# The expert's first bias as a one-row matmul, and one relu for two chunks

**Profile.** The page is one execution under the profiler, slowest core; times in us unless marked ns, Lnnn a source line. Parts: engine busy times, 40 slices in busy tenths (PEclk is TensorE's granted clock), DMA queues, the critical chain, the costliest instruction groups (busy, mean ns, idle before and its releaser), DMA issues.

```text
span 886.4 us, 13632 instructions
## 1 busy us (share of the span) xinstructions
PE 615.0 (69%) x3255; PEld 313.8 (35%) x3255; DVE 815.3 (92%) x1161; ACT 790.1 (89%) x1868; POOL 185.8 (21%) x243
## 2 busy tenths in 40 slices
PE   5666999999984557666576666756667576666764
PEld 4565887788762112112121221212112121121211
DVE  6754999999997699999999999999999999999996
ACT  3773887787787699999999999999999999999997
POOL 4412544544551210101101011010110101101010
PEclk9987999999997555555555555555555555555555
DMA  6000104131254100000000000000000000000000
GB/s 172 1 1 1 28 16 62 27 52 24 44 63 57 42 10 15 6 21 0 21 12 9 21 0 21 12 9 21 0 21 12 9 21 0 21 12 9 21 0 6
DMA packets 58995, 19.84 MB, mean 22 GB/s; under 512 B 48987, under 2 KB 58592, under 8 KB 58848
## 3 DMA queue, kind: packets, MB, share of 16 engines
q1 hardware_dynamic: 58976, 19.62, 11.2%
HBM read 13.84 MB, written 5.77 MB: 22 GB/s over the span
## 4 chain that ended last, share of the span: by engine, by line
ACT 49%; issue 29%; PE 10%; DVE 8%; DMA 1%; SPq 1%; ACTq 1%; POOL 1%; DVEq 0%; POOLq 0%
ACT ps L582 33%; ACT sp L564 9%; DVE lnm L859 5%; PE ps L1186 2%; PE ps L1157 2%; PE ps L1169 2%; ACT xkT L672 2%; PE ps L1208 1%; PE ps L1138 1%; ACT pTs L479 1%; DVE yTs L731 1%; ACT vs L479 1%; DVE st L703 1%; DMA scr_k<-parts 1%; ACT parts L645 1%
## 5 line engine op out<-in xcount | busy, mean ns | idle before, releaser
L859 DVE TENSOR_REDUCE lnm<-ps 128x1024 f32 (+1 forms) x512 | 586.5, 1212 | 12.4 <-PE ps L1208 12.4
L582 ACT ACTIVATE ps<-ps,lnm 128x1024 f32<-128x1024 f32 x512 | 557.6, 1091 | 5.5 <-DVE lnm L859 2.1
L1208 PE MATMUL ps<-kst,qst 48*128 48x512 bf16 x1024 | 302.0, 603 | 173.5 <-ACT ps L582 172.9
L1208 PEld LDWEIGHTS ps<-kst,qst 48*128 48x128 bf16 x1024 | 52.0, 101 | 404.2 <-ACT ps L582 376.7
L582 ACT ACTIVATION_READ_ACCUMULATOR ps<-ps,lnm (+1 forms) x512 | 102.3, 200 | 0.0
L448 POOL TENSOR_TENSOR fT<-fT,lnm 128x32 f32<-128x32 f32 x16 | 3.9, 246 | 465.2 <-ACT ps L582 465.2
L564 ACT ACTIVATE sp<-sp,z 128x128 f32<-128x128 f32 x256 | 99.0, 395 | 1.9 <-DVE z L838 1.7
L409 POOL TENSOR_TENSOR sp<-sp,z 128x512 f32<-128x512 f32 x64 | 65.2, 1041 | 117.3 <-DVE z L847 117.3
L1308 PE MATMUL ps<-xkT 128*128 128x128 f32 x128 | 39.1, 461 | 16.1 <-ACT ps L582 16.1
L564 ACT ACTIVATION_READ_ACCUMULATOR sp<-sp,z 128x1 f32 x256 | 49.8, 194 | 0.0
L1138 PE MATMUL ps<-xqf,wqT 128*128 (+1 forms) x256 | 36.0, 299 | 11.4 <-POOL win L378 9.8
(11 more groups left out here) (158 smaller groups left out, 666.4 us busy)
## 6 DMA issues: line engine op xcount, KB each, us to landing
qst<-scr_q SPq DMA_DIRECT2D x64, 96.0 KB, 2.4
scr_k<-parts SPq DMA_DIRECT2D x16, 96.0 KB, 1.9
scr_q<-parts SPq DMA_DIRECT2D x16, 96.0 KB, 2.0
kst<-scr_k SPq DMA_DIRECT2D x3, 384.0 KB
xs<-in_L_attn_x SPq DMA_DIRECT2D x4, 256.0 KB, 3.2
biasm<-in_alibi SPq DMA_DIRECT2D x1, 1024.0 KB, 5.4
scr_q<-parts SPq DMA_DIRECT2D x16, 64.0 KB, 1.8
out<-x SPq DMA_DIRECT2D x16, 64.0 KB, 1.6
```

Source lines behind the costliest of these rows:

```text
L582: act.activation(bank(b, 2), bank(b, 2), ACT.Exp, bias=col(lnm), accum_out=col(lz)).then_inc(l_slots, 1)
L859: dve.tensor_reduce(lnm[:, bass.ds(t, 1), i:i + 1].rearrange("p a b -> p (a b)"), bank(b, 2), AX.X, ALU.max, negate=True).then_inc(l_max, 1)
L1208: last = pe.matmul(ps[:, b + n, :], qst[rows, h, :], kst[rows, c, h, :], start=True, stop=True)
```

**Timings so far.**

- median of three runs: 888.01 us (886.57 to 889.1)
- the profiled execution: 888.2 us, its span 886.4 us
- VectorE (DVE) busy: 815.3 us, 92%
- ScalarE (ACT) busy: 790.1 us, 89%
- TensorE (PE) busy: 615.0 us, 69%
- GpSimd (POOL) busy: 185.8 us, 21%
- granted TensorE clock from 330 to 864 us: 0.50
- 826 to 864 us (38.00 us): DVE, ACT, PE busy: 37.80, 37.78, 24.69 us
- mean of one maximum, one exponential: 1212 ns, 1091 ns

**Computes.**

```python
xn = _layernorm(x, axis=-1)
...
scores = jnp.einsum('bh,he->be', x.mean(axis=1), Wr) + br
top1 = jnp.argmax(scores, axis=-1)
w1 = W1[top1]      # 128 x 512
c1 = b1[top1]      # 512
w2 = W2[top1]      # 512 x 128
c2 = b2[top1]
h = jax.nn.relu(jnp.einsum('bnh,bhf->bnf', x, w1) + c1[:, None, :])
out = jnp.einsum('bnf,bfh->bnh', h, w2) + c2[:, None, :]
```

**Change tried.** The bias row of the chosen expert is loaded as one row of 512 instead of 128 x 4. Behind each of the first-stage matmuls stands another one with a single row on its contracted side: the bias chunk as weights, a row of ones as data, accumulated into the same PSUM region. One relu without bias then reads both chunks, 128 x 256, in place of two with bias on 128 x 128.

```diff
-        c1T = sb("c1T", [P, FC])
+        b1_row = sb("b1_row", [1, FF])
...
-            sp_.dma_start(c1T[:], b1[bass.ds(e, 1), :].rearrange("e (p f) -> p (e f)", f=FC)).then_inc(exp_in, 16)
+            sp_.dma_start(b1_row[:], b1[bass.ds(e, 1), :]).then_inc(exp_in, 16)
...
                 b = 2 * (AT["AB"[g]] % BUFS)
-                for n in range(2):
-                    f = 2 * g + n
-                    last = act.activation(hT[:, f, :], ps[:, b, n * P:(n + 1) * P], ACT.Relu, bias=c1T[:, f:f + 1])
-                last.then_inc(h_ready, 1)
+                act.activation(hT[:, 2 * g:2 * g + 2, :].rearrange("p f c -> p (f c)"), ps[:, b, 0:2 * P],
+                               ACT.Relu).then_inc(h_ready, 1)
...
                 for n in range(2):
                     f = 2 * g + n
-                    last = pe.matmul(ps[:, 2 * (AT["AB"[g]] % BUFS), n * P:(n + 1) * P], w1e[:, f:FF:FC],
-                                     xn1T[:, tok(t)], start=True, stop=True)
+                    o = ps[:, 2 * (AT["AB"[g]] % BUFS), n * P:(n + 1) * P]
+                    pe.matmul(o, w1e[:, f:FF:FC], xn1T[:, tok(t)], start=True, stop=False)
+                    last = pe.matmul(o, b1_row[:, f:FF:FC], ones[0:1, :], start=False, stop=True)
                 last.then_inc(h_done, 1)
```

**Outcome.** The kernel now needs 6.4% more time.

| | before | after |
|---|---|---|
| median | 887.35 us (886.57 to 889.1, 4 runs) | 944.30 us (943.18 to 945.58, 4 runs) |
| span of the profiled execution | 886.4 us | 943.8 us |
| DVE, ACT, PE busy | 815.3, 790.1, 615.0 us | 815.3, 791.3, 661.1 us |

The ratio is 1.0639, with a 95% interval of 1.0617 to 1.0662. The kernel became 57 us slower, which is 56.95 / 32 = 1.78 us for each of the 32 turns A and B. VectorE does the same work in the same busy time, so the loss is idle time of VectorE. (The 32 turns include those of the first tile: its turn A begins at 294.4 us in the kernel before, ahead of the 330 us from which the loop runs without a break.)

The account below looks back on a forecast made before the run. The prediction took VectorE as pacing the second loop, with TensorE's added matmuls landing on its waits: 2 turns x 16 tiles x 1.05 us = 33.6 us, less about 1 us, on 888 gives 920.5; predicted 920 us, 8 in 10 between 904 and 928.

Parts of the forecast that it names:

- VectorE sets the pace of the second loop: In the second layer's loop over 16 tiles, VectorE's maxima follow without a gap, one every 1.15 us.
- ScalarE's saving lies off the path: A single relu saves ScalarE perhaps 0.2 us per turn, 32 times, but VectorE still gives one maximum every 1.15 us.
- TensorE has no room at turns A and B: Behind turn A slack for the next scores is about nil; behind turn B VectorE already waits for them, 0.19 us.
- added matmuls come out as waits of VectorE: All the added time per turn lands on VectorE's wait, as TensorE can't start earlier, waiting for the slot of four turns before.
- the size of the added matmuls: Two more f32 matmuls per turn, four passes of 128 columns, were put at 1.0 to 1.1 us per turn.
- The 1.10 us: In turn A, four first-stage passes begin at 705.92 and the next scores at 707.02, so they hold TensorE for 1.10 us.
- The forecast's other thought: That the added matmuls read only one row should save little, since the number of columns stays; no size given.

**Why the prediction was wrong.**

The direction and the path were right. It said that VectorE sets the pace of the second loop, that ScalarE's saving lies off the path, and that TensorE has no room at turns A and B, so that added matmuls come out as waits of VectorE. Each of the three was borne out. With the single relu alone, and the bias left out, the kernel took 887.34 us against 886.95 us. VectorE's busy time stayed at 815.3 us. And its waits for scores grew from 0.19 us once per tile to 1.92 us twice per tile.

The step that failed is the size of the added matmuls, "I estimate 1.0 to 1.1 us per turn": it priced them as four more passes like those already there and put nothing for setting one-row matmuls between 128-row ones. The measured growth is 1.78 us per turn, (944.30 - 887.35) / 32. The forecast of 920 us, with a range up to 928 us, lay 24 us under the measured 944.30 us.

The main cause of the outcome: at each of the 32 turns A and B TensorE works 1.8 us longer before it can write the next scores, and VectorE, which sets the pace and has no slack there, waits for them. The cost has two parts, about equal.

- The four added passes. With the bias matmul widened to 128 rows and nothing else changed in the order or the accumulation, the kernel took 917.53 us, against 886.95 us for the kernel before in the executions beside it: 30.6 us for the passes, 0.96 us per turn. The forecast of 1.05 us for them was slightly high. The 1.10 us that it took from the kernel before for four passes is the distance of two matmul starts and holds one change too, from 128 rows to the 48 rows of the scores. By the weight loads the same stretch is 1.23 us: 1.01 us of loads without a gap, and then 0.22 us idle.
- The changes of row count, from 128 to 1 and back and to the scores' 48. Weight, bias, weight, bias, scores has four of them in place of one. The three more cost 944.30 - 917.53 = 26.8 us, or 0.28 us each. Taking out one per turn by the order weight, bias, bias, weight gave 935.32 us, again 0.28 us per change, with all passes kept. This term wasn't in the forecast's sum at all.

Two different edits thus give the same price of a change: three times the 9.0 us that the new order saved is 26.9 us, against the 26.8 us by which the kernel with 128 rows of bias was faster.

The 0.22 us could have been read ahead of the result. In the kernel before, the weight loads behind the four 128-row passes carry "[0.22 <-issue]" at the first 48-row load, while those between equal passes carry nothing. The forecast looked at the matmul rows only, where this gap is hidden, as their modelled durations overlap. It showed one change alone, from 128 to 48 rows; that one between 128 rows and one costs as much only the runs showed.

The Trainium skill, page "TensorEngine Tiling (Array Packing)", section "Key Properties", says that going from one way of dividing the array to another drains TensorE. The traces agree as far as they go: behind such a block and in it the load port was idle for 0.22 us wherever the row count went from 128 to 1, from 1 to 128, from 128 to 48 or from 1 to 48, and not at all between 96 and 128 rows, where a bias matmul of 96 rows gave 917.77 us against 917.53 us with 128. The rows show idle time and not what the array does in it. That it is a drain is the page's word, and that few-row matmuls divide the array differently is an inference; no run here shows either.

The forecast's other thought, that reading one row saves little since the number of columns stays, held: four one-row weight loads in a run took 1.00 us, four of 128 rows 1.01 us. The Trainium skill, page "TensorE: Matmul & The Clock Gate", section "LDWEIGHTS (loading the stationary operand)", states the same for weight loads of 32 and 128 rows; the trace here agrees with it for one row.

**What to carry to other kernels.**

A one-row matmul that adds a bias isn't free: in f32 it cost here as much as a full one of 128 rows (0.47 us for its two passes at 1.2 GHz), and set between 128-row matmuls it cost 0.28 us more per change of row count. Where such matmuls are needed, put them side by side (935.32 us) or give them the rows of their neighbours (917.53 us), and count the changes in the sum. No kernel that added the bias on TensorE came back to the 887 us of the kernel before, which adds it on ScalarE. Before trading an engine's time for another's, look at which engine waits for which at that turn: here the relus' 0.62 us became 0.37 us on ScalarE, which had slack, and 1.78 us per turn was charged to TensorE, for whose scores VectorE, which sets the pace, was ready or already waiting.

**What the runs showed of the hardware.**

- A change between 128-row and one-row matmuls cost 0.28 us at a granted clock of 0.50, and 0.22 us of it shows as idle time of the weight loads ("issue", no releaser). The same 0.22 us shows from 128 to 48 rows and from 1 to 48. From 96 to 128 rows and back nothing shows, and the time is the same (917.77 and 917.53 us). Other counts weren't tried, and at a granted clock of 1.00 neither.
- The two score matmuls of a turn, which read rows from 0 and from 64 on, run side by side: in the kernel after at 748.00 us they start within 0.01 us of each other, and the two of the next turn 0.40 us later. A pair takes 0.61 us together in the kernel before, where one by itself takes 0.605 us on the mean. Eight of them, four turns in arrears, ran in 1.89 us.
- The granted clock stayed at 0.50 from 330 us to the last turns of the kernel after. With the bias matmul at 128 rows, its four bias passes without gaps behind the weight's, it rose to 1.00 for about 3.4 us behind ten of the turns A and B, and the time didn't change by it.
- A relu of 128x256 took 0.37 us and two of 128x128 took 0.62 us, and the difference didn't move the kernel's time.
